# Embedding lookups, pair products and a small network: two buffers for each of three PSUM tiles, and a finer order of the work

## The diff under test

`p_fetch`, `p_hot` and `pgram` get two banks each (`pgram` had four); a `look` now handles one table, so that its two banks alternate, and ScalarE copies a table for both tiles of the pair in one instruction. The looks stand between the groups of transposes. The ring of gathered rows is counted in groups (14 places of four rows) and no longer in tiles. The tables are staged in the last four places of that ring, and their rest in a tile that later holds `turned`, `pairs_t` and `h2`, where both were in `xt` before. In the start, ScalarE copies looked-up and fetched rows between the roundings of the tables, and VectorE builds a one-hot after each table. In the tail, the first layer of tile 14 stands ahead of the last group of transposes, and the layers of the last two tiles are cut into two parts, the second in a bank of `p_hot`. `NFIRST` is 8, so the list `extra` is empty, and the first pair looks up all eight tables, as it does in the kernel before. Longer runs of removed lines are left out of the diff; they stand in the kernel above.

```diff
+NFIRST = 8
+
+
+def groups_of(t):
+
+    slots = list(range(1, 1 + NFETCH))
+    groups = [slots[a:a + PER_GROUP] for a in range(0, NFETCH, PER_GROUP)]
+    if t < 2:
+        extra = list(range(1 + NFETCH + NFIRST, NF))
+        groups += [extra[a:a + PER_GROUP] for a in range(0, len(extra), PER_GROUP)]
+    return groups
...
+GROUPS = [(t, slots) for t in range(TILES) for slots in groups_of(t)]
+FIRST = [[t for t, _ in GROUPS].index(t) for t in range(TILES)] + [len(GROUPS)]
+
+PLACES = 14
+ROWS_AT = [16 * sum(len(s) for _, s in GROUPS[i % PLACES:i + 1:PLACES]) for i in range(len(GROUPS))]
+
+PER_PAIR = [NFIRST] + [NHOT] * (TILES // 2 - 1)
+LOOK_AT = [sum(PER_PAIR[:k]) for k in range(TILES // 2 + 1)]
...
-        stage = xt[:, 2, 0:2 * VC * D].rearrange("p (k c d) -> p k c d", k=2, c=VC)
-        rest = xt[:, 3, 0:2 * VC * D].rearrange("p (k c d) -> p k c d", k=2, c=VC)
+        stage = emb[:, PLACES - 4:PLACES, :, :].rearrange("p (k c) f d -> p k (c f) d", k=2)
+        late = sb("late", [P, NJ * SLOTS + KP * WIDE + M2 * WIDE])
+        rest = late[:, 0:2 * VC * D].rearrange("p (k c d) -> p k c d", k=2, c=VC)
+        turned = late[:, 0:NJ * SLOTS].rearrange("p (j g) -> p j g", j=NJ)
...
-        p_fetch = ctx.enter_context(nc.psum_tensor("p_fetch", [P, PER_GROUP, P], F32))
-        p_hot = ctx.enter_context(nc.psum_tensor("p_hot", [P, 2, WIDE], F32))
-        pgram = ctx.enter_context(nc.psum_tensor("pgram", [P, 4, 512], F32))
+        p_fetch = ctx.enter_context(nc.psum_tensor("p_fetch", [P, 2, PER_GROUP, P], F32))
+        p_hot = ctx.enter_context(nc.psum_tensor("p_hot", [P, 2, 512], F32))
+        pgram = ctx.enter_context(nc.psum_tensor("pgram", [P, HALVES, 512], F32))
...
+            def gather(i):
+                t, slots = GROUPS[i]
+                if i >= PLACES:
+                    pool.wait_ge(s_turned, i - PLACES + 1)
+                if i == PLACES - 4:
+                    pool.wait_ge(s_rest, NHOT)
+                for n, slot in enumerate(slots):
+                    f = SLOT_FEATURE[slot] - 1
+                    pool.indirect_dma_start(
+                        out=emb[:, i % PLACES, n, :], out_offset=None, in_=tables[f],
+                        in_offset=bass.IndirectOffsetOnAxis(ap=ids_sb[:, t, f:f + 1], axis=0),
+                    ).then_inc(s_rows[i % PLACES], 16)
...
             def turn(t, g):
...
+                i = FIRST[t] + g
+                pe.wait_ge(s_rows[i % PLACES], ROWS_AT[i])
+                wait(pe, s_x_fetch, i - 1)
+                for n in range(len(GROUPS[i][1])):
+                    last = pe.transpose(p_fetch[:, i % 2, n, :], emb[:, i % PLACES, n, :], ident[:])
                 last.then_inc(s_turned, 1)
...
+            def look(k, table):
+
+                at = LOOK_AT[k] + table
+                wait(pe, s_x_hot, at - 1)
+                pe.wait_ge(s_hot, at + 1)
+                if k < 2:
+                    pe.wait_ge(s_part[2], table + 1)
+                for part in range(3):
+                    for v in range(VC):
+                        last = pe.matmul(p_hot[:, at % 2, 0:WIDE], parts[:, table, part, v, :], onehot[:, at % RING, v, :],
+                                         start=(part == 0 and v == 0), stop=(part == 2 and v == VC - 1))
+                last.then_inc(s_looked, 1)
+
+            def gram(t, half):
+
+                if half == 0:
+                    pe.wait_ge(s_x_fetch, FIRST[t + 1])
+                    pe.wait_ge(s_x_hot, LOOK_AT[t // 2 + 1])
                     pe.wait_ge(s_x_dense, t + 1)
-                    wait(pe, s_flip, t - 1)
-                for c in range(u * UG, u * UG + UG):
-                    bank = 2 * (t % 2) + c // BG
-                    at = c % BG * NJ
+                wait(pe, s_flip, HALVES * (t - 1) + half + 1)
...
             for t in range(1, TILES - 1):
...
+                k = (t + 1) // 2
+                if t % 2 == 1:
+                    look(k, 0)
+                    turn(t, 0)
+                    gram(t - 1, 0)
+                    look(k, 1)
+                    turn(t, 1)
+                    gram(t - 1, 1)
+                    if t >= 3:
+                        layer1((t - 3) // 2, 0)
+                    turn(t, 2)
+                    look(k, 2)
+                    turn(t, 3)
+                    if t >= 3:
+                        layer1((t - 3) // 2, 1)
+                    look(k, 3)
+                    for g in range(4, FIRST[t + 1] - FIRST[t]):
+                        turn(t, g)
+                else:
+                    look(k, 4)
+                    turn(t, 0)
+                    gram(t - 1, 0)
+                    look(k, 5)
+                    turn(t, 1)
+                    if t >= 4:
+                        layer2(t // 2 - 2)
+                    gram(t - 1, 1)
+                    turn(t, 2)
+                    if t >= 4:
+                        layer3(t // 2 - 2)
+                    look(k, 6)
+                    turn(t, 3)
                     turn_pairs(t - 2, t // 2 - 1)
-                for n in ahead[2:3]:
-                    look(*n)
-                if t % 2 == 0:
+                    look(k, 7)
                     turn_pairs(t - 1, t // 2 - 1)
-                turn(t, 4)
+                    turn(t, 4)
 
             t = TILES - 1
             pair, one, two = len(BATCHES) - 3, len(BATCHES) - 2, len(BATCHES) - 1
             turn(t, 0)
-            for u in range(UNITS):
-                gram(t - 1, u)
+            gram(t - 1, 0)
+            gram(t - 1, 1)
             layer1(pair, 0)
             turn(t, 1)
             layer1(pair, 1)
...
             layer2(pair)
             turn(t, 3)
             layer3(pair)
+            turn_pairs(t - 1, one)
+            layer1(one, 0)
+            layer1(one, 1)
             turn(t, 4)
...
+            gram(t, 0)
+            gram(t, 1)
             layer2(one)
             layer3(one)
+            turn_pairs(t, two)
             layer1(two, 0)
+            layer1(two, 1)
             layer2(two)
             layer3(two)
...
+            dve.memset(xt[:, :, P * NF:ROW], 0.0).then_inc(s_pads, 1)
+            for k in range(2):
+                dve.memset(pairs[:, k, PAIRS:KP * P], 0.0).then_inc(s_pads, 1)
             dve.wait_ge(s_row_of, 1)
             first_rest(0)
             for n in range(NHOT):
                 if n + 1 < NHOT:
                     first_rest(n + 1)
                 last_part(n)
-                if n < RING:
-                    make_hot(0, n)
+                make_hot_until(n, n + 1)
+
+            looked = NFIRST
+            made = make_hot_until(NHOT, looked + RING)
             dve.wait_ge(s_part[2], NHOT)
...
             for t in range(1, TILES):
                 if t % 2 == 0 and t >= 4:
                     relu2(t // 2 - 2)
-                    put_y(t // 2 - 2)
                 flip(t - 1)
                 pick(dve, copy, t - 1, RECTS[0::2], 0)
-                looked += sum(len(HOT_GROUPS[h]) for _, h in looks(t))
+                if t % 2 == 0 and t >= 4:
+                    put_y(t // 2 - 2)
+                looked += NHOT // 2
                 made = make_hot_until(made, looked + RING)
+                if t == 2:
+                    dve.wait_ge(s_weights, 16 * LOADS)
+                    dve.tensor_tensor(w1_sb[:, KP, :], w1_sb[:, KP, :], w1b_sb[:], ALU.add).then_inc(s_w1, 1)
...
+            def copy_hot(k, table):
+
+                at = LOOK_AT[k] + table
+                act.wait_ge(s_looked, at + 1)
+                if table == 0:
+                    free_x(2 * k + 1)
+                t = 2 * k % XT
+                rows = xt[:, t:t + 2, 0:P * NF].rearrange("p t (g q f) -> p t q g f", q=Q, f=NF)
+                copy(rows[:, :, :, :, 1 + NFETCH + table],
...
             round_table(0)
...
                 if n + 1 < NHOT:
                     round_table(n + 1)
                 round_rest(n)
...
+                if n == 2:
+                    copy_dense(0)
+                if n >= 2:
+                    if n - 2 < NFIRST:
+                        copy_hot(0, n - 2)
+                    if n - 2 < FIRST[1]:
+                        copy_fetch(0, n - 2)
+            for table in range(NHOT - 2, NFIRST):
+                copy_hot(0, table)
             copy_dense(1)
             for t in range(1, TILES - 1):
...
+                k = (t + 1) // 2
+                if t % 2 == 1:
+                    copy_hot(k, 0)
+                    copy_fetch(t, 0)
+                    copy_hot(k, 1)
+                    copy_fetch(t, 1)
+                    copy_dense(t + 1)
+                    pick(act, copy, t - 1, RECTS[1::2], 1)
+                    if t >= 3:
+                        relu1((t - 3) // 2, 0)
+                    copy_fetch(t, 2)
+                    copy_hot(k, 2)
+                    copy_fetch(t, 3)
+                    if t >= 3:
+                        relu1((t - 3) // 2, 1)
+                    copy_hot(k, 3)
```

(172 more changed lines are left out.)

32 lines of the change are left out of this document (7 added, 25 removed).

## The computation

```python
e = jnp.stack([tbl_0[ids[:, 0]], ..., tbl_25[ids[:, 25]]], axis=1)         # (2048, 26, 128)
combined = jnp.concatenate([dense_features[:, None, :], e], axis=1)        # (2048, 27, 128)
interactions = jnp.einsum('bfd,bgd->bfg', combined, combined)
flat = interactions[:, _TRIU_I, _TRIU_J]                                   # 351 pairs
h = jnp.concatenate([dense_features, flat, dense_features], axis=1)        # 607 columns
h = jnp.maximum(h @ W_top1 + b_top1, 0.0)                                  # 512
h = jnp.maximum(h @ W_top2 + b_top2, 0.0)                                  # 256
y = h @ W_top3                                                             # 1
```

## Where the time went without the edit

| What | Before |
|---|---|
| Time, median of three runs | 462.47 us (459.98 to 462.98) |
| The profiled execution: its own time, its span | 456.52 us, 454.7 us |
| TensorE busy, matmuls (PE) | 371.4 us, 82% of the span |
| TensorE busy, weight loads (PEld) | 314.6 us, 69% |
| VectorE (DVE), ScalarE (ACT) busy | 159.0 us, 35%; 121.6 us, 27% |
| GpSimd (POOL) busy | 281.7 us, 62% |
| Granted TensorE clock, mean | 0.955 |
| Chain that ended last, by engine | PE 77%, ACT 10%, issue 5%, DVE 4%, DMA 3% |

### Its profile

How to read it: one execution, slowest core, us unless ns; L and a number is a source line. 1 busy time by engine, 2 the same in 40 slices (tenths; PEclk the granted TensorE clock), 3 DMA queues, 4 the chain that set the end, 5 groups by cost and what they waited for, 6 DMA issues and landing times.

```text
span 454.7 us, 14495 instructions
## 1 busy us (share of the span) xinstructions
PE 371.4 (82%) x6436; PEld 314.6 (69%) x6436; DVE 159.0 (35%) x655; ACT 121.6 (27%) x293; POOL 281.7 (62%) x295
## 2 busy tenths in 40 slices
PE   0608887979989798979989798888989698978876
PEld 0506765858767686858878587767868587867665
DVE  2986707060706133160706124070513415011111
ACT  3552222232211223131221323032221323122211
POOL 6887777777777777777777777777777740000000
PEclk9967999899999998999989699999989999997999
DMA  7666322322222223222232223222222210000000
GB/s 284 214 209 191 97 56 71 85 53 55 82 72 55 53 56 100 53 53 55 72 87 55 54 54 100 54 55 53 56 53 55 53 44 0 3 2 3 2 4 2
DMA packets 13680, 31.32 MB, mean 69 GB/s; under 512 B 5545, under 2 KB 6194, under 8 KB 13490
## 3 DMA queue, kind: packets, MB, share of 16 engines
q0 software_dynamic: 9216, 18.89, 16.2%
q1 hardware_dynamic: 4402, 11.50, 7.7%
HBM read 30.36 MB, written 0.01 MB: 67 GB/s over the span
## 4 chain that ended last, share of the span: by engine, by line
PE 77%; ACT 10%; issue 5%; DVE 4%; DMA 3%; SPq 0%; ACTq 0%; DVEq 0%
PE p_hot L272 38%; PE ph L316 12%; PE pgram L288 12%; PE pmix L326 6%; PE p_fetch L259 6%; ACT xt L501 5%; DMA xt<-tbl 3%; ACT h L554 2%; DVE xt L416 2%; PE pmix L334 2%; ACT pairs_t L501 1%; PE pmix L303 1%; DVE onehot L431 1%; ACT parts L501 1%; ACT pairs L501 1%
## 5 line engine op out<-in xcount | busy, mean ns | idle before, releaser
L240 POOL DMA_INDIRECT emb<-tbl,ids_sb x288 | 280.9, 975 | 88.8 <-issue 85.9
L272 PE MATMUL p_hot<-onehot,parts 128*128 128x256 bf16 x1536 | 182.4, 281 | 30.0 <-ACT xt L501 14.4
L272 PEld LDWEIGHTS p_hot<-onehot,parts 128*128 128x128 bf16 x1536 | 152.0, 101 | 53.5 <-issue 15.9
L431 DVE TENSOR_SCALAR onehot<-ids,row_of 128x256 bf16<-128x256 int16 x512 | 104.1, 297 | 2.9 <-PE p_hot L272 2.9
L501 ACT ACTIVATE xt<-p_hot 128x256 f32<-128x256 f32 x64 | 24.8, 455 | 203.9 <-PE p_hot L272 203.9
L259 PE MATMUL p_fetch<-ident,emb 128*128 128x128 f32 x288 | 46.6, 281 | 31.7 <-ACT xt L501 31.7
L446 DVE STREAM_TRANSPOSE turned<-pgram 128x832 f32<-128x832 f32 x16 | 16.8, 1050 | 147.9 <-PE pgram L288 147.9
L288 PE MATMUL pgram<-xt 128*32 128x26 f32 x4096 | 57.4, 200 | 7.5 <-issue 6.1
L501 ACT ACTIVATE xt<-p_fetch 128x512 f32<-128x512 f32 (+1 forms) x80 | 50.8, 635 | 47.7 <-PE p_fetch L259 47.7
L259 PEld LDWEIGHTS p_fetch<-ident,emb 128*128 128x128 f32 x288 | 33.8, 143 | 41.1 <-issue 38.8
L288 PEld LDWEIGHTS pgram<-xt 128*32 128x32 f32 x4096 | 49.3, 115 | 17.9 <-issue 14.8
(11 more groups left out here) (23 smaller groups left out, 66.9 us busy)
## 6 DMA issues: line engine op xcount, KB each, us to landing
emb<-tbl,ids_sb POOLq DMA_INDIRECT x288, 2.6
xt<-tbl SPq DMA_DIRECT2D x8, 512.0 KB, 3.6
ids<-ids_hot SPq DMA_DIRECT2D x8, 512.0 KB, 3.9
dense_sb<-dense_t SPq DMA_DIRECT2D x1, 1024.0 KB, 8.9
w_sb<-w1p SPq DMA_DIRECT2D x1, 768.0 KB
w_sb<-w SPq DMA_DIRECT2D x1, 512.0 KB
w_sb<-w1a SPq DMA_DIRECT2D x1, 256.0 KB
w1b_sb<-w1b SPq DMA_DIRECT2D x1, 256.0 KB
```

Source lines behind the costliest of these rows:

```text
L240: pool.indirect_dma_start(out=emb[:, t % EMB_TILES, c, :], out_offset=None, in_=tables[f], in_offset=bass.IndirectOffsetOnAxis(ap=ids_sb[: ...
L272: last = pe.matmul(p_hot[:, n, :], parts[:, table, part, v, :], onehot[:, at % RING, v, :], start=(part == 0 and v == 0), stop=(part == 2 ...
L431: last = dve.tensor_scalar(onehot[:, at % RING, v, :], ids_16[:, k % 2, table, :], row_of[:, v:v + 1], None, ALU.is_equal)
```

## Measured

Run time went down by 10.8%.

The changed kernel takes 414.58 us (median of 10 runs, 406.9 to 421.1); the kernel before took 459.03 us in the 10 runs that stood beside it. The medians' ratio is 0.903. The ratios of this text, 0.892 for the change with a 95% interval of 0.884 to 0.900, are formed from fast executions alone, those within 1.5% of the fastest of their kernel; for the changed kernel these are only two of the ten, 406.9 and 410.6 us. The profiled execution took 418.47 us, above the median, and its span is 416.6 us.

A forecast was written before the change was run, and what follows sets the result against it. The prediction took TensorE, busy 82% of the span, to bound the kernel; 34 us in the loop, 9 at the start and 3 in the tail would take 462.5 to about 416 us. It forecast 417 us, 405 to 434 eight times in ten.

The forecast's parts named there:

- the 46 us of the sum: Whole kernel: 34 us in the loop, 9 at the start and 3 in the tail, 462.5 to about 416 us.
- The loop: Transposes and turned pairs: two row banks and work between transposes hide 34 of TensorE's 38.6 us of waits for ScalarE.
- The start: Before the second lookup: copies between roundings and earlier one-hots end the last lookup near 46 us, not 55.2; 9 us.
- The tail: Last tiles: first layer of the last tile but one moves ahead of the last gram, relus overlap; about 3 us.
- GpSimd's bound near 400 us: Gathers: 288 need some 370 us, then the last tile's work; floor near 400 us, taking little of the 46.
- the forecast floor: End of kernel: gathers end at about 371 us, some 23 us of last-tile work follow; near 400 us.
- The rival: Loop: ScalarE's fixed order delays each single lookup about 1 us, eight a pair; near 470 us; slower given 0.04.

## Afterwards

### Why the prediction came out right, and which of its terms did not

The main cause: TensorE was held up by ScalarE's copies in the loop, and the new order of the loop, which puts a lookup or other matmuls between every two uses of a bank, takes these waits away. Waits for ScalarE were 31.7 us ahead of the transposes and 6.9 us ahead of the turned pairs; both are gone, and TensorE's idle time in the loop fell from 42.8 to 19.9 us. With the new order and only one bank for the gathered rows the kernel took 413.4 us, as with two (414.6), and no such wait came back; with the new order and the old start of ScalarE it took 414.8 us. The time fell from 459.0 to 414.6 us, and would have fallen further if the gathers had not become the next limit.

- **417 us forecast, 414.6 measured.** Size and direction were right, and the range held. The sum was 34 us in the loop, 9 in the start, 3 in the tail; between the first gram, the first transposes of the last tile and the end the trace shows 32.3, 8.1 and -2.3, or 29.5 and 10.9 for the first two when a lookup of 2.8 us that moved ahead of the first gram is counted in the loop. That the number came out so close is in part luck: TensorE's side was worth more than the 46 us of the sum, and the gathers, which were to take little, took the rest back. With 52 of the 288 gathers left out the kernel took 401.6 us, 58 us less than before.
- **The loop: two banks and the order hide nearly all waits, 34 us.** The waits for ScalarE went as said, but with the new order the second bank of the rows was not needed for it. Two banks for the rows in the old order gave 436.9 us, 22.6 us less than before, and part of the waits moved ahead of the second turned pairs (12.7 us in place of 6.9). TensorE's idle time in the loop fell by only 23 us, because waits for gathered rows came in, 13.9 us in the loop and 18.4 in all. What brought the term near its size is something that the prediction did not have: TensorE's busy time in the loop fell from 309.2 to 299.1 us, 2.8 us of it by the lookup that moved out, and the rest beside a granted clock of 1.00 in place of 0.97.
- **The start: 9 us.** Built into the kernel before by itself, the new start brought the first gram 11.2 us earlier and took the kernel to 449.3 us, some 10 us less. But in the changed kernel the medians show nothing of it: with ScalarE's old start put back, the first gram came 8.6 us later, the waits for rows fell from 18.4 to 4.8 us, and the time stayed at 414.8 us. The terms are not additive; adding them was the step that failed in form, though the sum survived.
- **The tail: 3 us gained.** It became 2.3 us longer (44.8 to 47.1 us). Waits for which the trace names no releaser grew by as much, from 3.1 to 5.4 us. What they are was not tried.
- **GpSimd's bound near 400 us, which "takes little of the 46".** This was the step that was wrong. The bound was taken from the gathers as they were, 975 ns each with the last at about 371 us. In the changed kernel a gather took 1024 ns, the last started at 384.4 us in place of 370.2, and GpSimd had 45% of the chain that ended last. With 52 of the 288 gathers left out the kernel took 401.6 us: the gathers held it up by some 13 us. Four gathers of the loop took 3.3 to 4.0 us, each beside a burst of one-hots right behind VectorE's copy of a result row, which the change had moved there. Moving this copy back ahead of the flip brought the last gather to 368.4 us and the time to 406.4 us, with a span of 402.9 us, near the forecast floor. By the medians 8 us of the 13 are due to that move; as the changed kernel's executions range from 406.9 to 421.1 us, this share is uncertain.
- **The rival: ScalarE's fixed order holds up each lookup.** It did not come. Waits of lookups for ScalarE are 1.0 us in all.

What stays open: which part of the new order matters most (single lookups with two banks, or where they stand) was not taken apart, how much the higher clock gave was not tried, and why a copy of one partition ahead of a burst of one-hots holds a gather up is not explained by these runs.

### What to carry to other kernels

A bank that waits for its copy can be given a second bank, or work of another kind can be put between its uses; here the new order was enough without a second bank for the rows, and that bank in the old order brought half of the gain. Before gains at different places are added up, look for the engine that comes next: an earlier start was worth some 10 us while TensorE set the pace, and nothing that the medians show once the gathers did. A bound that is read from a trace holds for the order of that trace: check it again after the change, engine by engine.

### What the runs showed of the hardware

An indirect gather took 0.94 us in GpSimd's timeline as a rule. In the start of the kernel before, gathers of 1.9 to 2.3 us stand beside VectorE's subtractions of the tables. The Trainium skill's page "SBUF — State Buffer", section "SBUF: two separate sides", says that GpSimd cannot write the descriptors of its DMAs while VectorE runs certain operations that take the port the two share, until the operation ends. These traces agree with a hold-up beside VectorE, but not with one operation as its length: a gather took 4.03 us beside 24 one-hots in a row that last 4.79 us, 0.2 us each, while the kernel before ran gathers of 0.94 to 1.06 us beside 32 of the same one-hots.

What told the two apart here was the operation ahead of the burst. In the profiles of four kernels with the result row's copy directly ahead of a burst (the changed one and three variants of it) there are 20 such bursts, and beside 12 of them a gather took 3.3 to 5.0 us; beside the others none took over 1.7 us. In the four profiles with the copy ahead of the flip (the kernel before, two variants of it, and the changed kernel with the copy put back) no gather of the loop took over 1.7 us.

TensorE's granted clock in the loop was 0.97 in the mean before and 1.00 after. Two stretches of the loop before, in the view of busy times by stretch (length, then busy us of TensorE, its weight loads, VectorE, ScalarE and GpSimd; then the granted clock, the DMA share and GB/s):

```profile
226.00:229.90 3.90, 2.12 (x45) 1.43 (x44) 0.00 (x0) 2.02 (x5) 2.98 (x4) 1.00 0.66 192
230.10:233.30 3.20, 3.20 (x104) 2.63 (x95) 0.00 (x0) 0.33 (x1) 2.29 (x4) 0.50 0.20 47
```

TensorE stood 1.8 of 3.9 us, waiting for the copies of rows, and then worked 3.2 us at 0.50, the lower of its two levels (1.2 of 2.4 GHz). If the stand is what brought the clock down, the waits there cost more than their own length. That the fewer waits kept the clock up in the changed kernel fits these rows; it was not tried by itself.
